# A second layer of graph attention: head loop unrolled over its eight heads, transposed output features, x parked in DRAM, and the last attention's exponentials turned by DMA

## The chip, the cores and the metric

The kernel runs on one NeuronCore of a Trainium2 chip. The metric is the time of one execution on the device in microseconds (us), smaller is better. A profile is one execution recorded by the hardware; its times below count from the start of its span. Engines are named as in the profile: PE (TensorE matmul) with PEld (its weight loads), DVE (VectorE), ACT (ScalarE), POOL (GpSimd), and SP, the engine that only issues DMAs (its queue is SPq).

## What is computed

Four graph layers follow one another on x (8 batches, 1024 nodes, 64 features), each with a residual sum and a layer norm. The change touches the second (L1) only. With 8 heads of 128 features:

```python
def gat_layer(x, graph, W, b):
    h = x @ W
    s = jnp.einsum('bnd,bmd->bnm', h, h) * graph
    s = jnp.where(s == 0.0, NEG_INF, s)
    a = jax.nn.softmax(s, axis=2)
    return jnp.einsum('bnm,bmd->bnd', a, h) + b
heads = jax.vmap(lambda W, b: gat_layer(flow_x, graph, W, b))(Wh, bh)
cat = jnp.moveaxis(heads, 0, 2).reshape(B, N, H * D)
x = jax.nn.leaky_relu(cat, negative_slope=0.01)
out = gat_layer(x, graph, W_out, b_out)
return jax.nn.leaky_relu(out, negative_slope=0.01)
```

So there are 64 attentions (8 batches by 8 heads) over 1024 nodes, and then 8 more, one for each batch, with the output weights.

## The kernel before

`layer1` runs three stages, each a block in which all engines have their own instruction lists and meet at the end.

`l1_prepare` splits x into two fp16 parts in `XP`, transposes them (`XT1`, `XT2`), forms the product of each head's weights with itself (`M12`), and fills `H2`, where the output features are added up, with a constant row (POOL, L1241).

`l1_heads` works on 64 units u, one batch and head each. A unit has 8 tiles t of 128 nodes. For a tile, PE makes the 1024 scores of 128 nodes in PSUM (`scores`, L1409), DVE adds the mask and takes the maximum into `Z` (`mask`, L1573), ACT takes the exponential (`exps`, L1514) and then rounds it to fp16 in `Hn` (`high`, L1524), POOL makes the rest `Ln` = Z - Hn (`low`, L1364), and SP has both turned by DMA into `EH` and `EL` (`turn`, L1345 and L1348), 16 transposing DMAs in each unit. `Z`, `Hn` and `Ln` are rings of 4 tiles; `EH` and `EL` have two halves of 4 tiles. When a half has landed, PE multiplies it with `XP` (`attend`, L1425 and L1426), 16 matmuls of 512 columns. Then the sums are inverted (`invert`, L1600 to L1605, three DVE instructions), spread (`spread_sums`, L1437), and used to scale the result into `OT` (`scale`, L1620). `times_w` (L1448) multiplies by the head's weights, ACT's `relu` gives `yr`, and `times_wout` (L1453, L1454) makes the output features of 4 tiles with 8 fp32 matmuls of 64 columns, whose weights are `OT` and `yr`; DVE adds them to `H2` (L1626).

Every engine has its order written out by hand, two tiles ahead for the scores, and a loop body of two units (`phases`, L1320), so that the tables of a head are copied to fixed places by POOL (`TS`, `TW`, L1371 and L1377). Waits are on semaphores that count tiles, halves or units.

`l1_output` does the last attention for 8 batches in the same way, but turns the exponentials on PE (L1817, fp32, to PSUM), from where ACT copies the fp16 part (L1877) and DVE makes the rest (L1946). There POOL only adds to X (L1760).

Of the kernel before, what the change touches and what calls it, by code (L numbers as in the profile page):

```python
# [19 lines left out]
ALU = mybir.AluOpType  # L20
# [1145 lines left out]

def l1_prepare(nc, w, c, X, st):

    with ExitStack() as ctx:
# [4 lines left out]
        bb = m.sb("bb", [P, HEADS, P])  # L1174
        lin = m.sb("lin", [P, D])
        psM = m.ps("psM", [P, HEADS, D])
        psW = m.ps("psW", [P, HEADS, D])
        psC = m.ps("psC", [P, D])
        psX = [m.ps(f"psX{i}", [P, N], F16) for i in range(2)]
        S = {k: m.sem("l1p_" + k) for k in ("x_hi", "x_lo", "m_ps", "m_abs", "m_max", "pow2", "inv", "scale", "ms",  # L1180
                                            "m_hi", "m_lo", "mask", "bb", "w_ps", "lin", "xt_ps", "xt_act", "xt_dve")}
        XP, M12, tab = st["XP"], st["M12"], st["tab"]
        with nc.Block() as block:

            @block.vector
            def _(dve):
                dve.tensor_copy(bb[:, :, :], bh[:, :].unsqueeze(2).broadcast_to([P, HEADS, P])).then_inc(S["bb"], 1)
# [22 lines left out]
                dve.tensor_scalar(out=lin[:, :], in0=psC[:, :], scalar1=SLOPE, scalar2=None, op0=ALU.mult)\  # L1210
# [24 lines left out]
            @block.gpsimd  # L1235
            def _(pool):
                pool.wait_ge(S["m_abs"], 2)
                pool.partition_all_reduce(top[:, 1, :], top[:, 0, :], P, bass.bass_isa.ReduceOp.max)\
                    .then_inc(S["m_max"], 1)
                pool.wait_ge(S["lin"], 1)  # L1240
                pool.tensor_copy(st["H2"][:, :, :, :].rearrange("p t b f -> p (t b) f"),  # L1241
                                 lin[:, :].unsqueeze(1).broadcast_to([P, NT * B, D])).then_inc(S["mask"], 1)

            @block.tensor
            def _(pe):
# [4 lines left out]
                pe.wait_ge(S["bb"], 1)  # L1250
# [3 lines left out]
                for h in range(HEADS):  # L1254
                    last = pe.matmul(psC[:, :], bb[:, h, :], tab[:, h, WOUT:WOUT + D],
                                     start=(h == 0), stop=(h == HEADS - 1))
# [20 lines left out]
def l1_heads(nc, c, st):  # L1277

    U = B * HEADS
    RING = 4
    with ExitStack() as ctx:
        m = Mem(nc, ctx)
        XT1, XT2, XP, M12, H2, tab = (st[k] for k in ("XT1", "XT2", "XP", "M12", "H2", "tab"))
        neg = c["neg"]
        TS = [m.sb(f"TS{q}", [P, 2]) for q in range(2)]
        TW = [m.sb(f"TW{q}", [P, TAB]) for q in range(2)]
        GT = [m.sb(f"GT{q}", [P, N], F16) for q in range(2)]
        gg = m.sb("gg", [P, NT, P], F16)  # L1290
        Z = m.sb("Z1", [P, RING, N])
# [5 lines left out]
        rinv = m.sb("rinv", [P, 4])  # L1297
        r16 = m.sb("r16", [P, 2, 4], F16)
# [12 lines left out]
            "scales", "weights", "g_ps", "g_hi", "g_lo", "gt_ps", "gt", "scores", "masked", "bias", "exps", "hi", "lo",  # L1311
            "o_ps", "rinv32", "rinv_hi", "rinv", "r_ps", "r_copied", "o_scaled", "y_ps", "y", "h2_ps", "h2")}
# [3 lines left out]
        def bh(u):  # L1316
            return (u // HEADS, u % HEADS)

        def ahead(u, q, t, last):

            return (u, q, t + 2) if t < NT - 2 else None if last else (u + 1, 1 - q, t - NT + 2)

        def phases(eng, unit):

            unit(0, 0, first=True)
            unit(1, 1, second=True)
            with eng.Fori(1, U // 2 - 1) as i:
                unit(2 * i, 0)
                unit(2 * i + 1, 1)
            unit(U - 2, 0)  # L1330
            unit(U - 1, 1, last=True)

        with nc.Block() as block:

            @block.sync
            def _(sp):
                def turn(u, t, first=False):
                    g, half, r = NT * u + t, t // 4, t % 4
                    if r == 0 and not (first and half == 0):
                        if not first:  # L1340
                            sp.wait_ge(S["o_ps"], 2 * u + half - 1)
                            apart(sp, c)
                    sp.wait_ge(S["hi"], g + 1)
                    apart(sp, c)
                    sp.dma_start_transpose(EH[half][:, :, cols(r)], Hn[:, r, :]).then_inc(hi_turned[r], 16)  # L1345
                    sp.wait_ge(S["lo"], g + 1)
# [3 lines left out]
                def unit(u, q, first=False, second=False, last=False):  # L1350
                    for t in range(NT):
                        turn(u, t, first)

                phases(sp, unit)

            @block.gpsimd
            def _(pool):
                def low(u, t, first=False):

                    g, half, r = NT * u + t, t // 4, t % 4  # L1360
                    pool.wait_ge(S["hi"], g + 1)
                    if not first or half:
                        pool.wait_ge(lo_turned[r], 16 * (2 * u + half))
# [3 lines left out]
                def stage_scales(u, q, early=False):  # L1367

                    if not early:
                        pool.wait_ge(S["exps"], NT * (u - 1))  # L1370
                    pool.tensor_copy(TS[q][:, :], tab[:, u % HEADS, SCALE_P:SCALE_N + 1]).then_inc(S["scales"], 1)  # L1371

                def stage_weights(u, q, early=False):

                    if not early:
                        pool.wait_ge(S["h2_ps"], 2 * u - 2)
                    pool.tensor_copy(TW[q][:, :], tab[:, u % HEADS, :]).then_inc(S["weights"], 1)  # L1377

                def unit(u, q, first=False, second=False, last=False):
                    for t in range(NT):  # L1380
                        low(u, t, first)
                        if t == 2 and not last:
                            stage_scales(u + 1, 1 - q, first)
                        if t == 3:
                            stage_weights(u, q, first or second)

                stage_scales(0, 0, True)
                phases(pool, unit)

            @block.tensor  # L1390
            def _(pe):
                def g_product(u):
                    b, h = bh(u)
                    for t in range(NT):
                        pe.matmul(psG[:, cols(t, D)], XT1[:, b, cols(t)], M12[:, h, :], start=True, stop=False)
                        last = pe.matmul(psG[:, cols(t, D)], XT2[:, b, cols(t)], M12[:, h, :], start=False, stop=True)
# [8 lines left out]
                def scores(u, q, t):  # L1405
                    b, _ = bh(u)
                    for xt, start in ((XT1, True), (XT2, False)):
                        for hf in range(2):
                            last = pe.matmul(psS[t % 2][:, cols(hf, HALF)], GT[q][:, cols(t)], xt[:, b, cols(hf, HALF)],  # L1409
                                             start=start, stop=not start)  # L1410
                    last.then_inc(S["scores"], 1)

                def turned(u, half, early=False):

                    if not early:
                        pe.wait_ge(S["o_scaled"], 2 * u + half)
                    for r in range(RING):
                        pe.wait_ge(hi_turned[r], 16 * (2 * u + half + 1))
                        pe.wait_ge(lo_turned[r], 16 * (2 * u + half + 1))

                def attend(u, half, j0):

# [1373 lines left out]
```

## Time and profile before

| what | value |
|---|---|
| median of 3 runs | 3142.12 us (3140.84 to 3143.25) |
| the profiled execution, its own time | 3140.36 us |
| its span | 3138.6 us |
| PE, DVE, ACT, POOL busy, share of the span | 82%, 79%, 73%, 65% |
| first and last scores' mask of `l1_heads` (L1573) | 927.3 and 2391.0 us |
| first instruction of `l1_output` (L1690) | 2418.15 us |
| first and last mask of `l1_output` (L1928) | 2433.9 and 2646.0 us |
| first instruction of the next layer norm | 2662.5 us |

Busy shares are over the whole span, in which the four layers have different limits; PE's busy time counts pipelined matmuls. A waiting engine is "idle before", and the releaser is what ended the wait. `x512` after a row is how often it ran.

### The profile page before, as it was taken

The numbers are of one execution on the slowest core, as the hardware profiler recorded it, in microseconds if no ns is written. First come the engines' busy times: TensorE is split into PE (matmuls) and PEld (weight loads), VectorE is DVE, ScalarE is ACT, GpSimd is POOL, SyncE is SP. The second block draws the span as 40 slices with busy tenths as digits, with TensorE's granted clock in tenths as the row PEclk, the third lists the DMA queues.
The fourth block names the chain that finished last, engine by engine and source line by source line (L and its number), as shares of the span: only waits on it lengthen the run. The fifth ranks groups of instructions, "written<-read, shape, count | busy, mean of one in ns | idle before, by whom it ended". The sixth has DMA issues, their size and how long they took to land. (4 is left out here: it accounts for less than half of the span.)

```text
span 3138.6 us, 55707 instructions
## 1 busy us (share of the span) xinstructions
PE 2562.4 (82%) x14130; PEld 1266.1 (40%) x14130; DVE 2494.1 (79%) x4175; ACT 2306.8 (73%) x3003; POOL 2029.7 (65%) x1120
## 2 busy tenths in 40 slices
PE   6856666666848999999999999999996887695785
PEld 4411111111434555555555555555553554353231
DVE  5689999999677888888888888888885898434895
ACT  1578888888548888888888888888885776221664
POOL 2379999999637777777777777777774001101786
PEclk9989999999959999999999999999998999796898
DMA  6187787878329999999999999999996000001000
GB/s 197 43 197 210 210 209 207 209 207 211 91 37 181 182 183 184 183 183 183 184 183 183 184 183 182 182 184 183 183 184 113 1 0 1 29 1 45 7 4 27
DMA packets 1147508, 435.36 MB, mean 139 GB/s; under 512 B 1106608, under 2 KB 1109808, under 8 KB 1146288
## 3 DMA queue, kind: packets, MB, share of 16 engines
q1 hardware_dynamic: 1147440, 434.52, 65.4%
q8 instruction: 34, 0.56, 0.1%
q14 instruction: 34, 0.28, 0.0%
HBM read 155.43 MB, written 6.29 MB: 52 GB/s over the span
## 5 line engine op out<-in xcount | busy, mean ns | idle before, releaser
L1364 POOL TENSOR_TENSOR Ln<-Z,Hn 128x1024 f16<-128x1024 f32 x512 | 1093.3, 2135 | 352.9 <-ACT Hn L1524 351.4
L1573 DVE CUSTOM_DVE_ANT_0 Z<-psS,neg 128x1024 f32<-128x1024 f32 x512 | 625.3, 1221 | 179.8 <-PE psS L1409 153.9
L1514 ACT ACTIVATE Z<-Z,nb,TS 128x1024 f32<-128x1024 f32 x512 | 630.5, 1232 | 129.6 <-DVE nb L1583 128.2
L845 POOL TENSOR_TENSOR X<-elu,cc 128x1024 f32<-128x1024 f32 x256 | 601.8, 2373 | 50.0 <-DVE elu L905 25.7
L1524 ACT ACTIVATE Hn<-Z 128x1024 f16<-128x1024 f32 x512 | 541.2, 1057 | 55.9 <-ACT Z L1514 42.3
L1409 PE MATMUL psS<-XT,GT 128*128 (+1 forms) x2048 | 530.5, 382 | 3.8 <-DVE mx L1573 1.6
L1425 PE MATMUL psAtt<-EH,XP 128*128 128x512 f16 x1024 | 391.6, 382 | 62.1 <-DMA EL<-Ln 60.7
L1426 PE MATMUL psAtt<-EL,XP 128*128 128x512 f16 x1024 | 391.0, 382 | 0.0
L926 ACT ACTIVATE elu<-v,aggP 128x1024 f32<-128x1024 f32 x256 | 294.0, 1149 | 77.6 <-DVE v L897 73.1
L860 PE MATMUL psB<-BS,SEL 128*128 (+1 forms) x512 | 162.4, 400 | 219.0 <-DVE v L897 212.2
L897 DVE SCALAR_TENSOR_TENSOR v<-hT,aggP,psB 128x1024 f32<-128x1024 f32 x256 | 325.5, 1271 | 12.5 <-PE psB L860 11.9
L905 DVE SCALAR_TENSOR_TENSOR elu<-psXe,elu 128x1024 f32<-128x1024 f32 x256 | 312.9, 1222 | 26.2 <-ACT psXe L931 19.8
L869 PE MATMUL psA<-X,SUM 128*64 128x512 f32 x1024 | 286.4, 640 | 2.5 <-POOL X L845 2.5
L931 ACT ACTIVATE psXe<-v,aggP 128x1024 f32<-128x1024 f32 x256 | 281.5, 1100 | 0.0
L1409 PEld LDWEIGHTS psS<-XT,GT 128*128 128x128 f16 x2048 | 190.3, 100 | 178.9 <-issue 11.2
L860 PEld LDWEIGHTS psB<-BS,SEL 128*128 (+1 forms) x512 | 31.4, 98 | 451.0 <-issue 363.3
L1425 PEld LDWEIGHTS psAtt<-EH,XP 128*128 (+1 forms) x1024 | 100.3, 98 | 270.6 <-issue 166.0
L1453 PE MATMUL psY<-TW,OT 128*128 128x64 f32 x1024 | 197.2, 274 | 10.7 <-ACT yr L1535 9.6
L1454 PE MATMUL psY<-TW,yr 128*128 128x64 f32 x1024 | 198.0, 275 | 0.0
L1453 PEld LDWEIGHTS psY<-TW,OT 128*128 128x128 f32 x1024 | 159.3, 191 | 49.2 <-ACT yr L1535 41.7
L1760 POOL TENSOR_TENSOR X<-X,out_o 128x256 f32 (+1 forms) x16 | 11.7, 729 | 225.3 <-DVE out_o L1968 175.9
L1454 PEld LDWEIGHTS psY<-TW,yr 128*128 128x128 f32 x1024 | 155.5, 192 | 0.0
(341 smaller groups left out, 4444.9 us busy)
## 6 DMA issues: line engine op xcount, KB each, us to landing
cc<-coef_rows SPq DMA_DIRECT2D x512, 256.0 KB, 4.1
EH<-Hn SPq DMA_TRANSPOSE x512, 3.3
EL<-Ln SPq DMA_TRANSPOSE x512, 3.3
adjT<-in_adjT SPq DMA_DIRECT2D x4, 1024.0 KB, 12.1
adjn<-in_adj SPq DMA_DIRECT2D x8, 512.0 KB, 5.9
X<-in_x SPq DMA_DIRECT2D x2, 2048.0 KB, 9.8
gP<-in_xT SPq DMA_DIRECT2D x8, 256.0 KB, 5.3
adjT<-adjH SPq DMA_DIRECT2D x1, 2048.0 KB
```

Source lines behind the costliest of these rows:

```text
L845: pool.tensor_tensor(out=y[:, k, :], in0=el[:, k, :], in1=cc[:, k, :], op=ALU.mult)\
L897: dve.scalar_tensor_tensor(out=v[:, k % RING, :], in0=st["hT"][:, b, :], scalar=st["aggP"][:, b, bass.ds(j, 1)], in1=psB[:, :], op0=ALU.su ...
L905: dve.scalar_tensor_tensor(out=el[:, k, :], in0=psX[k % 2][:, :], scalar=-1.0, in1=el[:, k, :], op0=ALU.add, op1=ALU.min).then_inc(S["elu" ...
L1364: pool.tensor_tensor(out=Ln[:, r, :], in0=Z[:, r, :], in1=Hn[:, r, :], op=ALU.subtract)\
L1409: last = pe.matmul(psS[t % 2][:, cols(hf, HALF)], GT[q][:, cols(t)], xt[:, b, cols(hf, HALF)], start=start, stop=not start)
L1425: pe.matmul(psA[:, :], XP[:, j, b, :], EH[half][:, j, :], start=(j == 0), stop=False)
L1426: last = pe.matmul(psA[:, :], XP[:, j, b, :], EL[half][:, j, :], start=False, stop=(j == NT - 1))
L1453: pe.matmul(psY[:, cols(t, D)], OT[:, cols(t)], TW[q][:, WLIN:WLIN + D], start=True, stop=False)
L1454: last = pe.matmul(psY[:, cols(t, D)], yr[:, cols(t)], TW[q][:, WOUT:WOUT + D], start=False, stop=True)
L1514: act.activation(Z[:, r, :], Z[:, r, :], ACT.Exp, bias=nb[:, r:r + 1], scale=TS[q][:, 0:1], accum_out=rs[q][:, t:t + 1]).then_inc(S["exps" ...
L1524: act.activation(Hn[:, r, :], Z[:, r, :], ACT.Copy).then_inc(S["hi"], 1)
L1573: dve.tensor_tensor_reduce(out=Z[:, r, :], in0=psS[t % 2][:, :], in1=neg[:, t, :], scale=1.0, scalar=LOWEST, op0=ALU.add, op1=ALU.max, acc ...
```

## The change

In `l1_prepare` SP also writes x to DRAM (`x_parked`); the filling of `H2`, the copy `bb` and the eight matmuls that used it go, and a column `lin` takes their place (8 matmuls with 2 columns). X's own memory then serves as `Z` in `l1_heads`.

In `l1_heads` the code runs over all 8 heads of a batch: 8 units before the loop, 8 in the loop body (6 iterations), 8 behind it, so the tables of a head have fixed addresses and `TS`, `TW` go. `times_wout` becomes two fp32 matmuls with 64 weight columns each and 512 moving columns, one into the upper and one into the lower half of psY, so the output features are transposed (`H2T`). Tiles 0 and 4 are rounded by POOL instead of ACT (`BY_POOL`). The rounded tile 7 is turned by PE and copied by DVE (`BY_PE`), not by DMA. The inverse sums' splitting goes from DVE to ACT (two) and POOL (one).

`l1_rows` is a new stage behind it: x is read back, 64 fp32 matmuls fold and turn `H2T` to `H2`, and ACT and DVE copy it out. `l1_output` turns its exponentials as `l1_heads` does: `high` on ACT, `low` on POOL, 16 transposing DMAs for each batch. `copy_output` goes from ACT to DVE.

```diff
+    BY_PE = (7,)
+    BY_POOL = (0, 4)
+    BY_ACT = (1, 2, 3, 5, 6, 7)
...
         def phases(eng, unit):
-
-            unit(0, 0, first=True)
-            unit(1, 1, second=True)
-            with eng.Fori(1, U // 2 - 1) as i:
-                unit(2 * i, 0)
-                unit(2 * i + 1, 1)
-            unit(U - 2, 0)
-            unit(U - 1, 1, last=True)
+            for k in range(HEADS):
+                unit(0, k)
+            with eng.Fori(1, B - 1) as b:
+                for k in range(HEADS):
+                    unit(b, k)
+            for k in range(HEADS):
+                unit(B - 1, k)
...
             @block.sync
             def _(sp):
...
+                    if t not in BY_PE:
+                        wait_high(sp, u, t)
+                        apart(sp, c)
+                        sp.dma_start_transpose(EH[half][:, :, cols(r)], Hn[:, r, :]).then_inc(hi_turned[r], 16)
+                    sp.wait_ge(S["lo"], NT * u + t + 1)
                     apart(sp, c)
                     sp.dma_start_transpose(EL[half][:, :, cols(r)], Ln[:, r, :]).then_inc(lo_turned[r], 16)
...
             @block.gpsimd
             def _(pool):
+                def high(u, t):
+                    pool.wait_ge(S["exps"], NT * u + t + 1)
+                    wait_high_free(pool, u, t)
+                    apart(pool, c)
+                    pool.tensor_copy(Hn[:, t % 4, :], Z[:, t % 4, :]).then_inc(S["hi_pool"], 1)
...
             @block.tensor
             def _(pe):
...
+                def turn_high(u, t):
+                    n = BY_PE.index(t)
+                    wait_high(pe, u, t)
...
+                    for j in range(NT):
+                        last = pe.transpose(psG16[:, cols(j)], Hn[:, t % 4, cols(j)], c["ident16"][:, :])
+                    last.then_inc(S["e_ps"], 1)
...
+                def times_wout(i, k):
                     pe.wait_ge(S["y"], i + 1)
-                    for t in range(4):
-                        pe.matmul(psY[:, cols(t, D)], OT[:, cols(t)], TW[q][:, WLIN:WLIN + D], start=True, stop=False)
-                        last = pe.matmul(psY[:, cols(t, D)], yr[:, cols(t)], TW[q][:, WOUT:WOUT + D],
-                                         start=False, stop=True)
-                    last.then_inc(S["h2_ps"], 1)
+                    pe.matmul(psY[0:D, :], tab[:, k, WLIN:WLIN + D], OT[:, :], start=True, stop=True)
+                    pe.matmul(psY[D:P, :], tab[:, k, WOUT:WOUT + D], yr[:, :], start=True, stop=True)\
+                        .then_inc(S["h2_ps"], 1)
...
+def l1_rows(nc, c, H2T, H2, X, x_parked):
...
+                for b in range(B):
+                    if b >= 4:
+                        pe.wait_ge((by_act, by_dve)[b % 2], b // 2 - 1)
+                    for t in range(NT):
+                        last = pe.matmul(ps[b % 4][:, t, :], H2T[:, b, cols(t)], FOLD[:, :], start=True, stop=True)
+                    last.then_inc(turned, 1)
...
 def l1_output(nc, c, X, H2, bout):
...
+            @block.sync
+            def _(sp):
+                def turn(b, t, first=False):
...
+                    sp.dma_start_transpose(EH[half][:, :, cols(r)], Hn[:, r, :]).then_inc(hi_turned[r], 16)
+                    sp.wait_ge(S["lo"], g + 1)
+                    apart(sp, c)
+                    sp.dma_start_transpose(EL[half][:, :, cols(r)], Ln[:, r, :]).then_inc(lo_turned[r], 16)
...
-                        for k in range(2):
-                            if not (first and t == 0):
-                                pe.wait_ge(S["lo"], 2 * g - 1 + k)
-                            for j in range(4):
-                                end = pe.transpose(psE[k][:, cols(j)], Z[:, t % 4, cols(4 * k + j)], ident[:, :])
-                            end.then_inc(S["transposed"], 1)
...
-                        dve.tensor_tensor(out=EL[half][:, 4 * k:4 * k + 4, cols(t % 4)],
-                                          in0=psE[k][:, :].rearrange("p (j n) -> p j n", n=P),
-                                          in1=EH[half][:, 4 * k:4 * k + 4, cols(t % 4)],
-                                          op=ALU.subtract).then_inc(S["lo"], 1)
```

Three places of the programs show how instructions move. The first is SP's queue in the loop of `l1_heads`, at the last three tiles of a unit. Before, the end of the body:

```order
L1348 DMA_TRANSPOSE EL1<-Ln1 128x8x128
L1343 REGISTER_ALU
L1345 DMA_TRANSPOSE EH1<-Hn1 128x8x128
L1348 DMA_TRANSPOSE EL1<-Ln1 128x8x128
L1343 REGISTER_ALU
L1345 DMA_TRANSPOSE EH1<-Hn1 128x8x128
L1348 DMA_TRANSPOSE EL1<-Ln1 128x8x128
L1327 REGISTER_ALU
L1327 COMPARE_AND_BRANCH
```

Now, the end of the first unit of the body, with the next unit behind it:

```order
L1376 DMA_TRANSPOSE EH1<-Hn1 128x8x128
L1377 REGISTER_ALU
L1379 DMA_TRANSPOSE EL1<-Ln1 128x8x128
L1377 REGISTER_ALU
L1379 DMA_TRANSPOSE EL1<-Ln1 128x8x128
L1170 ISA
L1348 REGISTER_ALU
L1376 DMA_TRANSPOSE EH0<-Hn1 128x8x128
```

Tile 7 has one transpose instead of two, so a unit has 15 instead of 16. Nearly every DMA has a register instruction in front of it, and the branch comes once in 8 units instead of once in 2. The second place is POOL's list in the loop, before (TS, TW: the copies of a head's scales and tables):

```order
L1364 TENSOR_TENSOR Ln1<-Z1,Hn1 128x1024
L1371 ISA
L1371 COPY TS1<-tab 128x2
L1361 REGISTER_ALU
L1364 TENSOR_TENSOR Ln1<-Z1,Hn1 128x1024
L1376 REGISTER_ALU
L1377 ISA
L1377 COPY TW0<-tab 128x259
```

Now, at tile 4 (X is the memory in which `Z` lies, r the fp16 sums):

```order
L1390 REGISTER_ALU
L1170 REGISTER_ALU
L1393 CAST Hn<-X 128x1024
L1348 REGISTER_ALU
L1400 TENSOR_TENSOR Ln<-X,Hn 128x1024
L1407 TENSOR_TENSOR r<-rinv,r 128x4
L1350 REGISTER_ALU
L1400 TENSOR_TENSOR Ln<-X,Hn 128x1024
```

A cast of 1024 columns and a subtraction of 4 stand twice in a unit where the two table copies stood once each. The third place is the output product on PE, before; the last two of four pairs that half a unit has:

```order
L1453 MATMUL psY<-TW,OT 128x64
L1454 MATMUL psY<-TW,yr 128x64
L1453 MATMUL psY<-TW,OT 128x64
L1454 MATMUL psY<-TW,yr 128x64
L1409 MATMUL psS<-XT,GT 128x512 x4
L1437 MATMUL psR<-ident,r 128x128 x8
```

Now, the whole product of half a unit:

```order
L1170 REGISTER_ALU
L1448 MATMUL psS<-XT,GT 128x512 x4
L1496 MATMUL psY<-OT,tab 64x512
L1497 MATMUL psY<-yr,tab 64x512
L1170 REGISTER_ALU
L1448 MATMUL psS<-XT,GT 128x512 x4
```

Eight matmuls of 64 columns became two of 512 with half the weight columns. With a matmul counted as two instructions (load and multiply) and one in fp32 as four, PE's body of this loop has 661 instructions before and 2,165 now; the whole block of `l1_heads` has 1,783 before and 6,135 now. The other engines' bodies now have 437 (DVE), 315 (ACT), 249 (SP) and 201 (POOL).

## Rows read from the trace of the kernel before

**Rows 1.** The page, part 2: the span in 40 slices of 78.5 us.
```profile
DMA  6187787878329999999999999999996000001000
```

**Rows 2.** Busy time by stretch: us, busy us (and instructions) of PE, PEld, DVE, ACT, POOL, then clock, DMA share, GB/s.
```profile
1200.00:1658.00 458.00, 434.08 (x2800) 243.62 (x2799) 377.78 (x761) 401.98 (x541) 350.70 (x201) 1.00 0.96 183
...
2490.00:2547.00 57.00, 50.78 (x315) 31.52 (x314) 52.30 (x112) 42.16 (x72) 2.91 (x4) 1.00 0.00 1
```

**Rows 3.** SP's queue in order of time across one turn of the loop of `l1_heads`.
```profile
1620.00 1.23 SPq L1348 DMA_TRANSPOSE EL<-Ln  x1
1621.99 1.23 SPq L1345 DMA_TRANSPOSE EH<-Hn  x1
```

**Rows 4.** What SP waited for between 930 and 2393 us: total, times, longest.
```profile
SPq L68 <- ACT Hn L1524: 10.4, 1, 10.4
```

**Rows 5.** Groups of `l1_heads`: busy us, mean ns of one, idle before them.
```profile
L1364 POOL TENSOR_TENSOR Ln<-Z,Hn 128x1024 f16<-128x1024 f32 x512 | 1093.3, 2135 | 352.9 <-ACT Hn L1524 351.4
...
L1524 ACT ACTIVATE Hn<-Z 128x1024 f16<-128x1024 f32 x512 | 541.2, 1057 | 55.9 <-ACT Z L1514 42.3
...
L1602 DVE SCALAR_TENSOR_TENSOR r<-rinv 128x4 f16<-128x4 f32 x128 | 138.0, 1078 | 4.4
...
L1605 DVE SCALAR_TENSOR_TENSOR r<-rinv,r 128x4 f16<-128x4 f32 x128 | 51.0, 399 | 4.4
...
L1594 DVE COPY GT<-psG 128x1024 f16<-128x1024 f16 x64 | 44.3, 692 | 30.1 <-PE psG L1402 30.1
```

**Rows 6.** DVE in order of time: L1602 while POOL stood idle.
```profile
1616.69 0.16 DVE L1602 SCALAR_TENSOR_TENSOR r<-rinv 128x4 f16<-128x4 f32 x1
```

**Rows 7.** PE in order of time in the first layer, and L1453 as it runs.
```profile
600.51 0.60 PE L860 MATMUL psB<-BS,SEL 128*128 x2 [0.87 <-DVE v L897]
601.05 1.08 PE L869 MATMUL psA<-X,SUM 128*64 128x512 f32 x4
...
1606.66 0.39 PE L1453 MATMUL psY<-TW,OT 128*128 128x64 f32 x2
1606.89 0.39 PE L1454 MATMUL psY<-TW,yr 128*128 128x64 f32 x2
```

**Rows 8.** SP's queue at one of six fetches of PE's code, and that packet (972 to 974 us).
```profile
973.22 2.31 SPq L1348 DMA_TRANSPOSE EL<-Ln  x1
975.64 1.25 SPq L1345 DMA_TRANSPOSE EH<-Hn  x1
...
q8 instruction: 1, 0.02, 3.5%
```

**Rows 9.** SP's queue beside a packet of q14 alone (996 to 998 us).
```profile
996.48 1.23 SPq L1345 DMA_TRANSPOSE EH<-Hn  x1
997.83 1.27 SPq L1348 DMA_TRANSPOSE EL<-Ln  x1
...
q14 instruction: 1, 0.01, 1.2%
```

**Rows 10.** `l1_prepare` in order of time: PE, and POOL with DVE behind it.
```profile
891.97 3.62 PE L1252 MATMUL psW<-tab,WhT 128*128 128x64 f32 x16
...
899.33 3.60 POOL L1241 COPY H<-lin 128x4096 f32<-128x4096 f32 x1 [2.32 <-DVE lin L1210]
899.77 3.18 DVE L1214 TENSOR_SCALAR tab<-top 128x8 f32<-128x8 f32 x1
```

**Rows 11.** Groups of `l1_output`, 2435 to 2660 us.
```profile
L1946 DVE TENSOR_TENSOR out_EL<-out_psE,out_EH 128x512 f16<-128x512 f32 x128 | 87.4, 684 | 5.9 <-ACT out_EH L1877 3.5
```

**Rows 12.** The end of `l1_heads`: PE's first matmul of the last half.
```profile
2403.09 0.58 PE L1425 MATMUL psAtt<-EH,XP 128*128 128x512 f16 x1 [3.08 <-DMA EL<-Ln]
```

**Rows 13.** A stretch behind the end of `l1_heads`, columns as in group 2 (clock 0.79).
```profile
2418.00:2420.00 2.00, 0.00 (x0) 0.00 (x0) 0.76 (x1) 1.85 (x2) 0.00 (x0) 0.79 0.01 4
```

**Rows 14.** The page, part 6: how long a transpose and a 2 MB load take to land.
```profile
EL<-Ln SPq DMA_TRANSPOSE x512, 3.3
...
X<-in_x SPq DMA_DIRECT2D x2, 2048.0 KB, 9.8
```

More of the change, by code:

```diff
@@ L1553, in unit @@
                             g_high(u + 1)
-                        behind(u, q, t, first, second)
+                        if t == 2 and there(u - 1):
+                            relu(2 * u - 2, k1)
+                        if t == 6 and there(u - 1):
+                            relu(2 * u - 1, k1)
                 g_high(0)
-                for t in range(2):
-                    exps(0, 0, t)
-                    high(0, t, True)
+                exps(0, 0, 0)
+                exps(0, 0, 1)
@@ L1642, in unit @@
-                def unit(u, q, first=False, second=False, last=False):
+                    if k == 0:
+                        apart(dve, c)
+                        dve.tensor_scalar(out=dst, in0=psY[:, :], scalar1=lin[:, 0:1], scalar2=None, op0=ALU.add)\
+                            .then_inc(S["h2"], 1)
+                    else:
+                        dve.wait_ge(S["h2"], i - 1)
+                        apart(dve, c)
+                        dve.tensor_tensor(out=dst, in0=psY[:, :], in1=dst, op=ALU.add).then_inc(S["h2"], 1)
@@ L1643, in unit @@
+                def unit(b, k):
+                    u = HEADS * b + k
+                    b1, k1 = shifted(b, k, -1)
+                    b2, k2 = shifted(b, k, -2)
                     for t in range(NT):
-                        new = ahead(u, q, t, last)
+                        new = ahead(b, k, t)
                         if new:
-                            mask(*new, early=first and t < 2)
+                            mask(*new)
                             bias(*new)
-                        behind(u, q, t, first, second)
@@ L1838, in unit @@
+                            scores(new[1], new[2])
+                        if not first:
+                            behind(b, t)
+                        if t == 1 and not last:
+                            turn(b + 1)
                         if t == 6:
-                            attend(q, 0, 4)
+                            turned(b, 0, first)
+                            attend(b, 0, 0)
                         if t == 7:
-                            if not last:
-                                pe.wait_ge(S["xg"], b + 2)
-                            else:
-                                pe.wait_ge(S["o1"], 2 * b)
@@ L1896, in unit @@
+                        if new:
+                            exps(*new)
+                            high(new[0], new[2], first and t < 2)
+                        if t == 2 and not last:
                             copy_turned(b + 1, 1 - q)
-                        if t == 6:
-                            copy_output(2 * b, first)
                 copy_turned(0, 0)
-                exps(0, 0, 0)
+                for t in range(2):
+                    exps(0, 0, t)
+                    high(0, t, True)
```

687 lines of the change are left out of this document (364 added, 323 removed).

## The prediction

> **What bounds the kernel now.** I read the page's slices first: the DMA engines are at nine tenths and more in 18 slices, and no other stretch of the kernel looks like that [rows 1]. That is `l1_heads`, and it is nearly half of the span. The stretches say the same: in 458 us of its loop the DMA share is 0.96 while PE, ACT, DVE and POOL are busy for 434, 402, 378 and 351 us [rows 2]. PE's 434 is high too, but it has gaps, so I looked at the queue that feeds the DMA: SP issues one transpose each 1.35 to 1.45 us, back to back [rows 3, 9], and had one wait of 10.4 us, at the beginning, and 0.8 us of others in 1463 us [rows 4]. The page's L68 there is a helper. So the order of ending is SP's: everything upstream fills four-tile rings and stands. The reader is to see from [rows 3] that a loop turn adds 0.6 us (1.99 between two issues instead of 1.4). The masks of 64 units span 1464 us, 22.9 us each, of which 16 x 1.39 = 22.2 is transposes and the rest are half ends and loop turns.
>
> The second attention is another thing. The DMA share is 0.00 there, and DVE is busy 52.3 of 57 us, PE 50.8 [rows 2]. DVE bounds it, at 26.9 us for a batch (first to last mask 212.1 us, 63 tiles).
>
> **The change, part by part**, against the profiled execution's own time, 3140.4 us, which is 1.7 below the median of the runs shown.
>
> *l1_prepare.* Parking x costs nothing: 2 MB land in 9.8 us [rows 14], and the stage has over 25 us beside it; if that cover were gone, 10 us. The fill of H2 by POOL goes, and with it the 3.0 us that an 8-column DVE instruction waited for it (3.18 against 0.16 for the next of its kind) [rows 10]. ACT's copies later stood about as long behind DVE. `bb` and half of the psC product's time go too. I take -4 (bounds 0 and -6).
>
> *l1_heads, transposes.* 960 instead of 1024, at 1.39 us: 1333 us in 959 gaps. Each half end adds about 0.12 (128 x 0.12 = 15) and five loop turns 0.5 each, 3. A residual that the same sum leaves for the kernel before (1463.5 worked out, 1468.5 measured from the first to the last issue) is kept, 5. Together 1356 against 1468: -112.
>
> *l1_heads, code.* When 16 KB of instructions are fetched (one q8 packet), the transpose beside it is late: 2.42 us to the next issue instead of 1.38 [rows 8] (the page has 34 of them). Six such packets in this stage, at 946 to 1008 and 2356 to 2374 us, cost between 0.4 and 1.1 us, mean 0.85; the 8 KB packets (q14) that I could see alone cost about 0.1 [rows 9]. In straight code a q8 packet comes with each 256 PE instructions or so, and none comes in the loop of the kernel before, which has 661. Now PE has 6,135 instructions in this stage, 24 packets if each is fetched once: 24 x 0.85 = 20 us against 6 x 0.85 = 5, +15. The loop's body is 2,165, 3.3 times the longest that the trace shows held. If it isn't held, five more turns fetch 8.5 packets each: 42 x 0.85 = +36 us. No row decides that. I take it as not held, because that is far from the longest loop shown and each straight block was fetched; bounds 0 and +36. The Trainium skill (Runtime: NRT & Kernel Launch, Instruction fetch mechanics) gives PE room for 2,048 instructions and says a taken branch out of that window forces a fetch; by that the body is reloaded and the sum stays as I have it. The same section calls such loads mostly hidden, which [rows 8] don't bear out while transposes run.
>
> *l1_heads, engines beside.* What remains for a unit is 21.2 us plus 0.9 for fetches. PE: 21.7 busy now (434/20). The output product took 0.22 us for each of 16 matmuls, 3.6 [rows 7]. In the first layer two fp32 matmuls with 64 weight columns each ran in 1.08 us together (four records) where one with 128 takes 0.85, so the new product is about 1.0 for a half, 2.0 for a unit; eight turns of tile 7 add 0.6. PE: 20.7. The skill (TensorEngine Tiling (Array Packing), Key Properties) says that a change of the tiling mode drains PE; the 64-column records start 0.54 us after two 512-column fp16 matmuls [rows 7], that is 0.1 us for a change, and four changes are 0.4 in 22. DVE: 18.9 now; two splitting instructions in each half go (1.08 and 0.40) [rows 5], -3.0, and the copy of tile 7 (0.69 as L1594 [rows 5]) and wider sums (+0.55) come: 17.1. ACT: 20.1 busy; two of eight roundings at 1.06 [rows 5] go, four short ones at about 0.2 come: 18.9. POOL: 17.5; the table copies (0.6) go, two casts come at 0.9 ns a column from the fill (3.60 us for 4096 columns) [rows 10], 2 x 1.05, and two short ones: 19.3. All lie under 22.1, the nearest PE and POOL. So I cost them at nothing, and the cover is DMA's own time; gone, PE's waits decide (a rival). The work on r16 now goes ACT, ACT, POOL, and PE waits for it in order, but a ring of four tiles (10.6 us) is longer than mask, exponential, cast, low and product (about 8 us).
>
> *Its end.* From the last landed transpose (2403.1) to the next stage (2418.2) are 15 us, part of it at the lower clock (0.43 from one attend matmul to the next, later 0.22) [rows 12]. The smaller product shortens that by 2. -2.
>
> *l1_rows.* New: x back, 9.8 us [rows 14], beside 64 fp32 matmuls of 64 columns. These take 0.22 at 2.4 GHz [rows 7] and 0.45 at 1.2 GHz (16 records in 3.62) [rows 10]: 14 or 29 us. PE comes from a sparse end and a 2.4 us gap; in the kernel before its clock fell at that place [rows 13], and in `l1_prepare` 10.5 us of the same matmuls didn't raise it [rows 10]. I take 27 for PE, the nearer end, 1 for the last copy, 1.5 for the block's meeting: +29 (bounds +17, +33).
>
> *l1_output.* DVE loses L1946, 16 x 0.60 (start to start) in a batch = 9.6 [rows 11], and gets the output copies, 1.2: 24.7 - 8.4 = 16.3 busy; with the small gaps 18. But POOL now runs 8 x 2.1 us in a batch, and DVE instructions with two SBUF inputs waited for it before: 1.08 [rows 5] instead of 0.16 [rows 6], the 8-column one 3.0 [rows 10]. Ten instructions of a batch are of this kind (split, the four copies to XA and XB, the bias and slope of the output), five of them first in their group: 5 x 0.92 + 5 x 0.24 = 5.8. So DVE 24, with some waiting 25; DMA 16 x 1.4 = 22.6. 8 x (25.0 - 26.9) = -15. The last tile then goes through ACT, POOL, two transposes, 3.3 us of landing [rows 14] and a drained PE: +7 for it. Sum -8 (bounds -28, DMA alone bounds it, and +12).
>
> **Sum:** -4 - 112 + 15 + 36 - 2 + 29 - 8 = -46: **3094 us**.
>
> **Rivals.**
> 1. *The loop's code is held.* For it: loops of 661 instructions are. Then 36 us less: **3058**.
> 2. *The compute engines hold each other up.* PE and POOL would be at nine tenths and more, and waits in order (PE's for the DMA, then DVE's for PE) cost 1.4 us of a unit now. If they keep that on PE's 20.7 with POOL's casts late, a unit is 22.5, fetches hidden in it: 64 x 22.5 = 1440 against 1464, -24 in place of -61, sum -9; with a better `l1_output` about -20: **3120**. Against it: PE's load falls by 1.0.
> 3. *Slower: every engine's loop is reloaded, and small packets cost as much as large ones.* The other four bodies have 1,202 instructions, 9.4 packets of 128, 47 in five turns, and 15 more in the straight code. At 0.1 they are 6 us; at 0.85, if they hit the one DMA engine that is last, 53: 3094 + 53 = **3147**. It decides from 0.75 us a packet. For it: nothing shows a loop of 437 on DVE; against: the q14 packets [rows 9].
> 4. *The matmul pair doesn't run side by side* (0.85 each): PE 22.1 in a unit, and it becomes the bound at about 23: no gain in heads, +15 for the rest: 3150. [rows 7] speaks against it; it goes with rival 3's chance.
>
> **How the numbers follow.** Forecast 0.42, rival 1 0.28, rival 2 0.18, rivals 3 and 4 0.12. The range reaches from rival 1 with a good `l1_output` in part (3045) to rival 2 with its unknowns (3135); below and above lie the ends of rival 1 and rivals 3 and 4. A measurement can tell about 0.2%, 6 us, from no change: faster 0.86, same 0.04, slower 0.10.
>
> **What would show it.** In the profile after: SP's pitch still 1.39, 15 in a unit of 22.1 us; q8 packets, 34 before, near 90 if the loop is reloaded (24 in the stage and 42), near 50 if held. L1496 and L1497 starting together. DVE's copies XA, XB longer than 0.42. `l1_rows` about 28 us with a clock of 0.50. I am wrong if SP waits for `lo` or `hi` for tens of us in `l1_heads`, or if DVE, not the DMA, is idle least there.

## The result and the profile after

| | us |
|---|---|
| changed kernel, median of 4 runs | 3185.24 (3181.78 to 3186.68) |
| kernel before, median of 4 runs beside them | 3142.68 (3140.84 to 3143.44) |
| ratio, 95% interval | 1.0135 (1.0117 to 1.0152) |
| profiled execution of the changed kernel, its own time and its span | 3186.1 and 3184.1 |

The change costs 43 us; 3094 with a range of 3045 to 3135 was forecast. The two traces, cut at the same places, say where (profiled executions, 45.7 us apart):

| stretch | before | after | difference | forecast |
|---|---|---|---|---|
| first mask of `l1_heads` at | 927.3 | 924.3 | -3.0 | -4 |
| first to last mask of `l1_heads` | 1463.7 | 1461.4 | -2.3 | -61 |
| last mask of `l1_heads` to first mask of `l1_output` (with `l1_rows`) | 42.9 | 70.3 | +27.4 | +27 |
| first mask of `l1_output` to the next layer norm | 228.7 | 251.5 | +22.8 | -8 |

So two terms failed: `l1_heads` by 59 us and `l1_output` by 31 us.

**`l1_heads`.** The page's DMA slices, which answer to [rows 1], with the granted clock above them:

```profile
PEclk9989999999859999999999999999996778797797
DMA  5188787788239999999999999999992655001000
```

The stage looks as full as before. Busy time between 1200 and 1658 us (columns as in [rows 2]):

```profile
1200.00:1658.00 458.00, 409.79 (x2441) 186.75 (x2440) 340.06 (x693) 368.04 (x573) 380.39 (x237) 0.99 1.01 171
```

No engine is near its limit: PE fell from 434 to 410, and the bytes fell from 183 to 171 GB/s. Yet the DMA share rose. A higher share with fewer bytes is not a DMA that does more. The waits of SP between 930 and 2393 us are as few as in [rows 4]:

```profile
SPq L68 <- POOL Ln L1400: 8.2, 3, 7.7
SPq L68 <- PE psAtt L1476: 0.2, 1, 0.2
```

So I listed the 960 starts of SP's transposes and took their differences. The 16 units in straight code take 21.6 us each (the first takes 29.8), the 48 in the loop 22.7, and five of them, at the loop's branches, 27.4 to 28.1. SP's queue in order of time, first in straight code, then in the loop; no q8 packet (16 KB of PE's code) falls between these starts, though one of q14 (8 KB) does in the loop, at 1437.4:

```profile
1009.65 1.27 SPq L1376 DMA_TRANSPOSE EH<-Hn  x1
1011.03 1.26 SPq L1379 DMA_TRANSPOSE EL<-Ln  x1
...
1437.19 1.23 SPq L1376 DMA_TRANSPOSE EH<-Hn  x1
1438.61 1.23 SPq L1379 DMA_TRANSPOSE EL<-Ln  x1
1440.03 1.24 SPq L1376 DMA_TRANSPOSE EH<-Hn  x1
```

From start to start it is 1.38 us above and 1.42 below. Over the stage the medians within a half unit are 1.38 us in straight code and 1.42 to 1.44 in the loop. Then one branch, first SP's queue across it:

```profile
1286.31 1.39 SPq L1376 DMA_TRANSPOSE EH<-Hn  x1
1287.87 3.52 SPq L1379 DMA_TRANSPOSE EL<-Ln  x2
1296.27 1.24 SPq L1376 DMA_TRANSPOSE EH<-Hn  x1
```

Other engines at the same branch, in order of time:

```profile
1290.59 1.05 PE L1448 MATMUL psS<-XT,GT 128*128 x4 [2.10 <-issue]
...
1292.41 1.23 DVE L1608 CUSTOM_DVE_ANT_0 X<-psS,neg 128x1024 f32<-128x1024 f32 x1 [3.69 <-PE psS L1448]
```

And the instruction packets from 1286 to 1298 us, with those of the whole execution (34 and 34 before):

```profile
q14 instruction: 6, 0.05, 1.1%
q8 instruction: 2, 0.03, 1.0%
...
q8 instruction: 101, 1.65, 0.2%
q14 instruction: 144, 1.18, 0.1%
```

The pair behind 1287.87 ends at 1291.4, and SP issues nothing until 1296.27. The reader is to see that no wait on a semaphore is shown there: PE stands for "issue" (a wait for nothing that the profile shows), DVE for PE, and SP has no row at all, while eight instruction packets pass. The two of q8 are PE's. The six of q14 don't name the engines that they feed; that SP's own code is among them is inferred from its 4.9 us without a wait.

**`l1_rows`** went as forecast. PE, then the stretch (columns as before); the granted clock is 0.50, so 1.2 GHz, for all 28 us, although PE never stops:

```profile
2411.25 27.57 PE L1725 MATMUL rows_ps<-rows_FOLD,H2T 128*128 128x64 f32 x128 [2.10 <-DVE rows_FOLD L1730]
```
```profile
2411.00:2439.00 28.00, 27.57 (x128) 27.38 (x128) 2.41 (x5) 2.39 (x4) 0.00 (x0) 0.50 0.20 75
```

**`l1_output`.** The same columns, 2510 to 2670 us, then its longest waits (total, times, longest) and four DVE groups between 2455 and 2680 us (busy, mean ns, idle before):

```profile
2510.00:2670.00 160.00, 114.60 (x465) 56.35 (x464) 108.47 (x210) 101.88 (x130) 100.25 (x54) 0.78 0.61 137
```
```profile
ACT out_Z L1968 <- DVE out_nb L2026: 53.6, 27, 2.6
DVE out_Z L2019 <- PE out_psS L1894: 42.8, 21, 3.5
POOL out_Ln L1862 <- ACT out_Hn L1977: 41.7, 37, 2.5
PE out_psB L1918 <- DVE out_OT L2033: 40.1, 10, 4.7
```
```profile
L2010 DVE COPY out_XA<-out_XG 64x1024 f16<-64x1024 f16 x14 | 14.3, 1020 | 5.1 <-ACT out_XG L1964 4.9
...
L2002 DVE SCALAR_TENSOR_TENSOR out_HP<-XP,out_sc,out_HP x6 | 12.1, 2014 | 1.6 <-DVE out_HP L1998 1.6
...
L2010 DVE COPY out_XB<-out_XG 64x1024 f16<-64x1024 f16 x14 | 5.9, 424 | 0.4
...
L1998 DVE TENSOR_SCALAR out_HP<-XP,out_sc x6 | 4.7, 780 | 0.1
```

Nothing bounds this stage. DVE and PE are busy 0.68 and 0.72 of it, the DMA share is 0.61, and the clock is at 0.78: everybody waits for somebody. The one wait that a queue's order makes is the last of the four. PE waits for OT 10 times, 4.0 us each. Five rows show why, at one half's end (in order of time):

```profile
2562.42 2.13 POOL L1862 TENSOR_TENSOR out_Ln<-out_Z,out_Hn 128x1024 f16<-128x1024 f32 x1 [0.26 <-ACT out_Hn L1977]
...
2563.19 2.08 DVE L2010 COPY out_XA<-out_XG 64x1024 f16<-64x1024 f16 x2 [0.54 <-ACT out_XG L1964]
...
2565.31 1.22 DVE L2019 CUSTOM_DVE_ANT_0 out_Z<-out_psS,neg 128x1024 f32<-128x1024 f32 x1
...
2566.71 0.68 DVE L2033 COPY out_OT<-out_psA 128x512 f32<-128x512 f32 x1
...
2567.44 1.45 PE L1918 MATMUL out_psB<-out_SUM,out_OT 128*128 128x64 f32 x8 [3.49 <-DVE out_OT L2033]
```

The copy stands behind a mask in DVE's queue, which itself stood behind the two copies to XA. The first of these took 1.63 us instead of 0.42, for it began inside POOL's subtraction and ended 0.28 us behind it; in all seven batches it did so. So 1.2 us of this wait are DVE's contention with POOL. Meanwhile PE has nothing, and behind the gap it runs slower: a matmul of L1908 takes 0.63 us at 2571 where it took 0.38 at 2560.

### The profile page after: what moved, and what is told of

Read it like the earlier page. It is cut to its first block and busy times, and to the rows that moved or that the text cites. A ratio compares the mean times of both kernels' runs of the same rounds, so it can differ in the third digit from the quotient of the medians.

```text
span 3184.1 us, 51621 instructions
## 1 busy us (share of the span) xinstructions
PE 2490.8 (78%) x12722; PEld 1073.6 (34%) x12722; DVE 2342.5 (74%) x3875; ACT 2205.1 (69%) x3055; POOL 2275.2 (71%) x1312
## 5 line engine op out<-in xcount | busy, mean ns | idle before, releaser
L1400 POOL TENSOR_TENSOR Ln<-X,Hn 128x1024 f16<-128x1024 f32 x512 | 1090.5, 2134 | 211.4 <-ACT Hn L1555 169.4
L1608 DVE CUSTOM_DVE_ANT_0 X<-psS,neg 128x1024 f32<-128x1024 f32 x512 | 625.2, 1221 | 316.4 <-PE psS L1448 270.8
L1547 ACT ACTIVATE X<-X,nb,tab 128x1024 f32<-128x1024 f32 x512 | 632.1, 1235 | 218.3 <-DVE nb L1615 205.9
L1555 ACT ACTIVATE Hn<-X 128x1024 f16<-128x1024 f32 x384 | 405.9, 1057 | 62.9 <-ACT X L1547 21.0
L1448 PEld LDWEIGHTS psS<-XT,GT 128*128 128x128 f16 x2048 | 183.9, 99 | 242.0 <-issue 70.6
L1862 POOL TENSOR_TENSOR out_Ln<-out_Z,out_Hn 128x1024 f16<-128x1024 f32 x64 | 139.5, 2183 | 72.9 <-ACT out_Hn L1977 72.9
L190 POOL TENSOR_TENSOR X<-X,mean 128x512 f32<-128x512 f32 x16 | 24.7, 1547 | 196.2 <-DVE mean L152 196.2
L1393 POOL CAST Hn<-X 128x1024 f16<-128x1024 f32 x128 | 132.8, 1038 | 29.2 <-ACT X L1547 29.2
L2480 POOL TENSOR_TENSOR add_NM<-add_cB,add_posT 128x1024 f32<-128x1024 f32 x64 | 134.8, 2137 | 8.1 <-DVE add_ET L2734 4.5
L1496 PE MATMUL psY<-OT,tab 128*64 128x512 f32 x256 | 138.8, 624 | 0.8 <-ACT yr L1571 0.8
```

What stands on the lines that cost most here:

```text
L1400: pool.tensor_tensor(out=Ln[:, r, :], in0=Z[:, r, :], in1=Hn[:, r, :], op=ALU.subtract)\
L1448: last = pe.matmul(psS[t % 2][:, cols(hf, HALF)], GT[k % 2][:, cols(t)], X12[:, b, cols(hf, HALF)], start=start, stop=not start)
L1547: act.activation(Z[:, r, :], Z[:, r, :], ACT.Exp, bias=nb[:, r:r + 1], scale=tab[:, k, SCALE_P:SCALE_P + 1], accum_out=rs[k % 2][:, t:t + ...
L1555: act.activation(Hn[:, t % 4, :], Z[:, t % 4, :], ACT.Copy).then_inc(S["hi"], 1)
L1608: dve.tensor_tensor_reduce(out=Z[:, r, :], in0=psS[t % 2][:, :], in1=neg[:, t, :], scale=1.0, scalar=LOWEST, op0=ALU.add, op1=ALU.max, acc ...
```

## The experiments

Each is compared with the kernel before, run beside it on the same chip (3141 to 3143 us). The stage's length is from SP's first to its last transpose: 1468.4 us before, 1466.1 in the changed kernel.

**1 and 2. Register instructions on SP.** In the loop, SP has about one register instruction for a pair of transposes before (7 in a unit of 16 transposes), and nearly one for each transpose in the changed kernel (13 in a unit of 15). Experiment 1 starts the semaphore `lo` at 1:

```diff
+                pool.sem_inc(S["lo"], 1)
                 stage_scales(0, 0, True)
...
-                    sp.wait_ge(S["lo"], g + 1)
+                    sp.wait_ge(S["lo"], g + 2)
```

> The kernel before, with one register instruction more on SP for each pair of transposing DMAs in the loop of l1_heads (the semaphore lo starts at 1, so its value differs from that of hi), nothing else moved. Theory A, SP's own issue sets the pace of the stage: in the traces a pair takes 2.75 us in straight code with no register instruction, 2.81 in the loop of before with one and 2.87 in the loop of the changed kernel with two, so 480 more at 0.06 us are +29 us, 3171. Rival, the DMA engines set it (their share is 0.96): SP has slack, no change, 3142, and a pair stays at 2.81.

3146.0 us, ratio 1.0012 (1.0002 to 1.0021), median of 10. The edit did not add what it was meant to add: the value for `lo` is now that of the next tile's `hi`, so one register instruction does for both (8 in a unit instead of 7), and it moved, from in front of EH to in front of EL. That is a small result in itself. Before, the medians over 40 units were 1.34 us from EH to EL and 1.46 from EL to EH; now they are 1.42 and 1.35 in the first tile, 1.45 and 1.36 in the second. The longer step followed the register instruction. Experiment 2 starts `lo` at 100 (waits at g + 101 and g + 97):

> The kernel before, with the semaphore lo started at 100 instead of 0, so that no value is shared and each transposing DMA in the loop of l1_heads has a register instruction of its own on SP: 480 more in all (sp_registers had only moved them). Theory A, SP's issue sets the pace: a pair of transposes goes from 2.81 to 2.87 us, +29 us, 3171. Rival, the DMA engines set it: no change, 3143.

3166.18 us, ratio 1.0075 (1.0059 to 1.0092), +23.6 us; the stage is 1493.3 us, +24.9, that is 0.052 us for each of 480 instructions. SP in order of time, at a place of the loop:

```profile
1433.82 1.26 SPq L1348 DMA_TRANSPOSE EL<-Ln  x1
1435.26 1.24 SPq L1345 DMA_TRANSPOSE EH<-Hn  x1
1436.67 1.26 SPq L1348 DMA_TRANSPOSE EL<-Ln  x1
```

A pair takes 2.85 us where it took 2.81 (medians 1.43 + 1.42 and 1.34 + 1.46). Theory A holds: with register instructions among the transposes SP's issue sets the pace, not the DMA engines at their share of 0.96. (DVE and ACT also got 8 register instructions each in the body; both have slack of over 10% there, 378 and 402 busy in 458 us [rows 2].)

**3. A long body in the kernel before.**

```diff
-            with eng.Fori(1, U // 2 - 1) as i:
-                unit(2 * i, 0)
-                unit(2 * i + 1, 1)
+            with eng.Fori(0, 5) as i:
+                for k in range(6):
+                    unit(12 * i + 2 * k + 2, 0)
+                    unit(12 * i + 2 * k + 3, 1)
```

> The kernel before with a loop body of 12 units instead of 2 in l1_heads (5 iterations for 30). Arithmetic, transposes and register instructions for each unit stay. Theory B, a body of some 4,000 PE instructions isn't held, its fetches delay transposes and each taken branch costs about 5 us: 77 more q8 packets at 0.8 us are +62, turns are 4 x 5 - 29 x 0.5 = +6: about 3210, and q8 packets rise from 34 to about 110. Rival, fetches are hidden or the body is held: -12 us for the saved turns, 3130.

3218.21 us, ratio 1.0235 (1.0218 to 1.0252), +75.5 us, all in the stage (1543.6 us, +75.2). A unit is 23.8 us where it was 23.0, and one in twelve is 29.1 to 31.3. The page:

```profile
q8 instruction: 119, 1.95, 0.3%
q14 instruction: 132, 1.08, 0.1%
```

This is code alone, without any other part of the change. The 85 packets more of q8 cost 75.2 us and the 12 that 25 saved branches of 0.5 us give, 87 in all: 1.03 us for each, with the q14 packets that come with it and with the stalls at the four branches. These are 24 of the 87 (29.85 us on average for the unit with a branch instead of 23.8); the other 63 are 0.74 us for each packet of q8.

**4. Straight code.**

```diff
-            with eng.Fori(1, B - 1) as b:
-                for k in range(HEADS):
-                    unit(b, k)
-            for k in range(HEADS):
-                unit(B - 1, k)
+            for b in range(1, B):
+                for k in range(HEADS):
+                    unit(b, k)
```

> The changed kernel with l1_heads as 64 units of straight code, no loop. Theory A with B, the loop costs register instructions on SP (0.05 us for each transpose) and reloads at its branches: all units then take the 21.6 us that the 16 straight ones take now, where the 48 looped ones take 22.7 and each turn 5 more: 48 x 1.1 + 25 = -78 us, 3107. Rival, the loop's units are slow because the compute engines hold each other up once the pipeline is full: only the turns' 25 us go, 3160.

3110.29 us, ratio 0.9899 (0.9882 to 0.9915): 75 us less than the changed kernel. The stage is 1392.0 us, and a unit 21.6 throughout. SP's queue, where the loop had 1.42:

```profile
1287.56 1.26 SPq L1374 DMA_TRANSPOSE EH<-Hn  x1
1288.93 1.27 SPq L1377 DMA_TRANSPOSE EL<-Ln  x1
1290.32 1.27 SPq L1374 DMA_TRANSPOSE EH<-Hn  x1
```

The compute engines do more in the same time than in the loop (PE 429.87 of 458 us, POOL 406.80), so they had not held the loop up.

**5. A short body in the changed kernel.** The loop has 2 units again, 30 times; head tables 0 and 1 serve for all heads, so the kernel leaves out the features of the other six, while the amount of work is the same.

```diff
-    U = B * HEADS
+    HEADS, PAIRS = 2, 32
+    U = PAIRS * HEADS
...
-            with eng.Fori(1, B - 1) as b:
+            with eng.Fori(1, PAIRS - 1) as b:
...
-                                             X12[:, b, cols(hf, HALF)], start=start, stop=not start)
+                                             X12[:, b // 4, cols(hf, HALF)], start=start, stop=not start)
```

> The changed kernel with a loop body of 2 units instead of 8 in l1_heads (30 iterations), otherwise the same instructions with a register instruction for each transpose on SP. For that the tables of heads 0 and 1 are used for all eight heads, so the features computed are those of two heads only; the work is of the same size. Theory B, the long body's code is what the loop pays for beyond the registers: a unit takes 15 x 1.43 + 0.2 + 0.35 for half a turn = 22.0 us and no turn takes 5: 60 x 22.0 + 4 x 21.6 + 8 = 1414 in place of 1465, total 3135. Rival, the units are slow because engines wait for each other: 22.7 us each as now, 3165.

3130.04 us, ratio 0.9961 (0.9947 to 0.9975): 55 us less than the changed kernel. The stage is 1410.9 us, a unit 21.9 on average, with 32 packets of q8 and 36 of q14. This is the forecast's rival 1 (the loop's code is held) made real. Against the changed kernel it has 69 packets of q8 fewer and 24 branches more, so the packets cost (55.2 + 12) / 69 = 0.97 us each, the stalls at the branches included, and (67 - 25) / 69 = 0.61 without them (5 us at each of five): about the price of experiment 3 again. Against experiment 4 it lacks fetches and has the register instructions, and is 19 us longer in the stage.

**6. The last attention alone.** The changed kernel with the `l1_output` of before (its whole function is put back).

> The changed kernel with the last attention (l1_output) of the kernel before. Theory C, the new l1_output is itself the slower one by 23 us (first mask to the next layer norm 251 against 229 us): 3162. Rival, the stage is slow because l1_rows leaves TensorE at half clock: the old one then loses as much, 3180 or more.

3166.45 us, ratio 1.0075 (1.0058 to 1.0092): 19 us less than the changed kernel. (`l1_heads` is 5 us longer in this trace, 1466.7 between its masks; the last attention itself gives the 23 back.) Its first and last masks are 212.2 us apart, as before, though it begins behind `l1_rows` and its low clock. The rival falls.

**7. Who copies OT.**

```diff
@@ l1_output, act
+                def copy_output(i, early=False):
+                    act.wait_ge(S["o_ps"], i + 1)
+                    if not early:
+                        act.wait_ge(S["on_ps"], i)
+                    act.activation(OT[:, :], psA[:, :], ACT.Copy).then_inc(S["ot"], 1)
...
                     for t in range(NT):
                         new = ahead(b, q, t, last)
+                        if not first:
+                            behind(b, t)
                         if new:
                             exps(*new)
@@ l1_output, dve
-                    if t == 0:
-                        copy_output(2 * b - 2, early)
...
-                    if t == 4:
-                        copy_output(2 * b - 1)
```

> The changed kernel with copy_output of l1_output on ACT again, at the head of steps 0 and 4, all else as changed. Theory D, the stage is slow because PE waits for OT (41.5 us of 170) behind a mask in DVE's queue and runs at a clock of 0.77 for its gaps: the wait goes, the clock rises to over 0.9, and l1_output takes 230 us or less instead of 251: about 3163. Rival, the pace is set by the chain of a tile through mask, exponential, cast, subtraction and the DMA with its ring of four: as slow as now, 3185.

3164.56 us, ratio 1.0073 (1.0056 to 1.0089): 20.7 us less than the changed kernel. The masks of the stage span 209.9 us, where they spanned 228.0. PE's wait for OT and the busy times of the same 160 us:

```profile
PE out_psB L1918 <- ACT out_OT L1983: 19.4, 12, 2.1
```
```profile
2510.00:2670.00 160.00, 120.39 (x515) 56.59 (x514) 119.94 (x221) 122.13 (x161) 109.40 (x60) 0.86 0.71 153
```

The wait is less than half in sum, and the longest is 2.1 us instead of 4.7. The clock is 0.86, not the 0.9 that I expected, so PE still has gaps. That the clock rose is seen; how much of the 20.7 us is the clock's and how much the wait's own, this run doesn't part. Nor does it reach the forecast: 26.7 us a batch are left where 25.0 were forecast, 13 us in all.

**8. POOL's first subtraction.** In straight code, POOL subtracts 4 columns of a tile of its own before its first work.

```diff
+                pool.memset(touch[:, :], 0.0).then_inc(touched, 1)
+                pool.wait_ge(touched, 1)
+                apart(pool, c)
+                pool.tensor_tensor(out=touch[:, 0:4], in0=touch[:, 4:8], in1=touch[:, 8:12], op=ALU.subtract)
                 phases(pool, unit)
```

> The straight-code version of the changed kernel, with one small subtraction of 4 columns on POOL before its first tile in l1_heads. In all versions of the changed kernel POOL stands for 7.1 us between its first cast and its first subtraction although their input is there, and SP waits for it. Theory E, this is paid at POOL's first subtraction of the stage, wherever it stands: done early it hides beside the 29 us in which POOL has nothing to do, and the total falls by 7 us, 3103. Rival, it is tied to the place behind the first cast (a fetch of code there, or a wait that the trace doesn't show): no change, 3110.

3102.1 us against 3110.29, ratio to the kernel before 0.987 (0.9853 to 0.9886). The interval overlaps that of experiment 4, but each of its four runs is below each of experiment 4's, and the traces are plain. POOL in the changed kernel, and then here:

```profile
927.33 1.04 POOL L1393 CAST Hn<-X 128x1024 f16<-128x1024 f32 x1 [29.17 <-ACT X L1547]
935.42 8.37 POOL L1400 TENSOR_TENSOR Ln<-X,Hn 128x1024 f16<-128x1024 f32 x4 [7.06 <-ACT Hn L1555]
```
```profile
919.02 0.11 POOL L1422 MEMSET touch<- 128x12 f32 x1 [19.78 <-POOLq L59]
926.43 0.19 POOL L1425 TENSOR_TENSOR touch<-touch 128x4 f32<-128x4 f32 x1 [7.30 <-issue]
928.40 1.04 POOL L1393 CAST Hn<-X 128x1024 f16<-128x1024 f32 x1 [1.78 <-ACT X L1551]
929.62 6.30 POOL L1400 TENSOR_TENSOR Ln<-X,Hn 128x1024 f16<-128x1024 f32 x3 [0.18 <-POOL Hn L1393]
```

The 7 us went with the first subtraction to a place where nobody waits, and the first unit takes 23.2 us instead of 30.2.

**9 to 11. Together.** Straight code with the old last attention, straight code with OT copied by ACT, and that with experiment 8's edit as well.

> The changed kernel with l1_heads as straight code and the l1_output of the kernel before. If the two effects are apart, they add: 3110 - 19 = 3091. If the longer code or the clock left by l1_rows reaches into the last attention, 3100 or more.

3089.29 us, ratio 0.9832 (0.9815 to 0.9848).

> Straight-code l1_heads, and the changed l1_output with its copy_output on ACT. If effects add: 3110 - 21 = 3089, the same as with the old l1_output. A result under 3083 would say that the transposes by DMA pay in the last attention, one over 3095 that they cost.

3088.94 us, ratio 0.9835 (0.9819 to 0.9851). In the last attention the transposes by DMA neither pay nor cost once OT is copied in time.

> All three edits together: l1_heads as straight code, POOL's small subtraction early, copy_output on ACT. If they add: 3185 - 75 - 8 - 21 = 3081, 61 us under the kernel before.

3081.39 us, median of 5, ratio 0.9804 (0.979 to 0.9817). The effects add, and this version beats both kernels: 61 us under the kernel before, 104 under the changed one.

## Why the prediction was wrong, by its steps

*What bounds the kernel.* "SP's order of ending" was right, and [rows 3] and [rows 9] were even the right rows. What I took from them was one pitch, 1.39 us, as if it belonged to a transpose. It is near the mean of 1.34 and 1.46, 1.40, and the longer step holds a register instruction. I had printed the new queue, with a register instruction in front of nearly every DMA, and gave it no price. That is the first failed step: 48 looped units x 15 x (1.43 - 1.39) = 29 us, less 4 for the straight units at 1.375: **+25**. Experiment 2's price gives 16 for the added instructions (13 in each looped unit, where the old rate makes 6.6 for 15 transposes: 6.4 x 48 x 0.052); most of the rest is the 0.01 between 1.39 and 1.40. My own sum had warned of that: its terms, put to the kernel before, give 1023 x 1.39 + 128 x 0.12 + 29 x 0.5 + 6 x 0.85 = 1457 us, not the 1463.5 that I noted, so 11.5 us and not 5 were missing there.

*Code.* The mechanism was right: the body isn't held, and fetches aren't hidden beside the transposes. The term was mis-sized. It had 15 + 36 = 51 us for 60 packets more at 0.85; there are 69 more in the stage and they cost 0.97 to 1.03 each with what comes with them, about 69: **+18**. The price from [rows 8] was read at single fetches of PE, and it was not too low: 44 of the 69 us are 0.64 for each packet. What it lacked is the branch, at which PE's code and that of others is reloaded at once and SP issues nothing: 5 us for each of five, 25 of the 69. The count that I gave for q8, "near 90 if reloaded", came out as 101. Here the Trainium skill (Runtime: NRT & Kernel Launch, Instruction fetch mechanics) and the trace agree that a taken branch out of the window forces a fetch. That section of the Trainium skill names a window of two blocks of 256 instructions, and 2,048 as PE's room; the body of 661 of the kernel before was held, so for PE the larger figure fits. Its "mostly hidden", which is about crossing from one block of code to the next, the trace doesn't bear out in this stage: the fetches away from the branches cost 63 us in experiment 3.

*POOL's start,* 7 us, was in no term: **+7**. The kernel before shows no such delay; 10.3 us of idle time stand ahead of its first subtraction, in which 7 would be hidden. The change set a cast there, with the subtraction right behind it. Of the 59 us some 9 are left. About 3 of them lie at the units' ends in the loop (1.62 us by the median, where the terms so far give 1.55); the rest I can't place.

*Engines beside.* Costed at nothing, and that stands: experiment 4 runs the same work at 21.6 us a unit. The pair of matmuls does run side by side (PE in order of time), so rival 4 falls, and rival 2 (the engines hold each other up in `l1_heads`) falls with experiment 4:

```profile
1291.57 1.12 PE L1496 MATMUL psY<-OT,tab 128*64 128x512 f32 x1
...
1291.58 1.12 PE L1497 MATMUL psY<-yr,tab 128*64 128x512 f32 x1
```

*l1_prepare* (-3.0 for -4), the *end* and *l1_rows* (+27.4 for +27) were right, with the lower clock.

*l1_output.* Forecast -8, measured +22.8. The added tail was right (last mask to the next norm 23.6 instead of 16.5 us, +7). DVE's contention with POOL was there too: XA's copies take 1.02 us on average instead of 0.42 (1.63 and 0.42) and the second instruction of the split 2.0, while XB's copies kept their 0.42; DVE's sum stayed low enough, 0.68 of 28.9, which is 19.6 us a batch where 24 was forecast. The failed step is "DVE ... gets the output copies, 1.2". I charged the copy's own time and didn't ask what it stands behind and who waits for it. It stands behind masks and copies, and PE waits. 28.9 us a batch instead of 25.0 was the price, and experiment 7 took 18 of the masks' 228 back by that edit alone. That is 18 of the 31 us by which this term was off; the other 13 stay open.

*The rivals.* The result, 3185, lies beyond all of them. Rival 3 (3147) had the right side and half the right reason, reloads of all engines. Rival 1's 3058 for a held loop is 3130 by experiment 5: 36 us were forecast for reloading the body and 55 measured, and the other errors (pitch, POOL's start, `l1_output`) remain in it. My tests for being wrong looked for waits of SP. There were none: an issuing engine that is late by its own instructions waits for nothing that a trace names. Only the starts of its instructions show it.

## What to carry to other kernels

When a queue sets the pace, take its pitch apart by what stands between two issues, in straight code and in loops, and price the new queue instruction by instruction; a register value shared between neighbouring waits is worth 0.052 us, 4% of a transpose's 1.39, here. Unrolling inside a loop has two regimes here. A body that is held (661 instructions of PE) fetches nothing and pays 0.5 us at its branch. One that isn't held (2,165 and more) pays 0.6 to 0.75 us for each 16 KB of PE's code and 5 to 6 us at each branch, about 1 us for each 16 KB in all, so that no loop at all was the fastest form: it fetches once for each stretch of code, and has neither the branches nor SP's register instructions. When an operation is moved to a less loaded engine, charge the wait of its consumer: what it queues behind, not its duration.

## What the runs showed of the hardware that was not expected

- POOL's first two-input subtraction of `l1_heads` came 7.1 to 7.3 us late, whatever its size (4 or 1024 columns), and also behind a memset that ran without delay (experiment 8). A cross-partition reduction was POOL's last large work ahead of it, 20 to 30 us before, in both. The first subtraction of `l1_output` also follows one, with 13.3 us between, in which 7 would be hidden. Whether the reduction is the reason wasn't tried.
- PE was busy without a gap for 27.6 us with fp32 matmuls of 64 columns and stayed at the granted clock of 0.50 throughout.
- The DMA share is not comparable between forms: 183 GB/s came with 0.96 in the looped kernel before and 1.05 in straight code (experiment 4), 179 GB/s with 0.94 in experiment 5. So it was no measure of how near the DMA engines were to their limit. What sets the 1.375 us in straight code, SP's 1.23 us for each issue with its waits or the engines, stays open.
